# A wave-filter and feed-forward block on 8 cores: the first norm moved to ScalarE, and the filter's negacyclic half as three products of 256

## Chip, cores and metric

The kernel runs on the 8 cores of one Trainium2 chip. Each core gets two of the 16 sequences of the batch and works alone; nothing passes between cores. The metric is the device time in microseconds of the slowest core, the median of three runs.

## What is computed

The reference, cut to what matters (x is 16 x 2048 x 1024, float32):

```
h = layernorm(x) * (1 + ca) + sa
# filter: circular convolution over the 1024 features with an even spectrum
x1 = ifft(fft(h) * filt).real
bits = (x1 @ W_el + b_el > 0)                 # 24 bits of a token
corrected = golay(bits)                       # a syndrome of 12 bits, some bits flipped
x = x + ga * (x1 + corrected @ W_le + b_le)
h = layernorm(x) * (1 + cb) + sb
r = clip(layernorm(h) @ router_W.T + router_b, -10, 10)
phi, idx = top_k(softplus(r), 8)
Z = phi / (sum(phi) + 1e-6) * tanh(sum(phi))
dyn = sum_k (h . U[idx_k]) * Z_k * V[idx_k] * gamma      # U, V: 512 unit rows
static = gelu(h @ W1.T) @ W2.T                           # 1024 -> 4096 -> 1024
x = x + gb * (static + dyn)
```

The six modulation rows sa, ca, ga, sb, cb, gb come from silu(c) @ wmod, once for each sequence.

## The kernel before

The convolution is split by the symmetry of its length: sums and differences of the four quarters of the features give two cyclic parts of 256 (tensor `cab`) and one negacyclic part of 512 (tensor `nn`, a Toeplitz table of 896 columns). Tokens go in tiles of T = 256 (two halves g = 0, 1 of 128), 16 tiles (NT) a core. Matmul operands are bf16, sums float32 in eight PSUM banks: bA, bB, bC, bD are banks 0 to 3, banks 4 to 7 collect the output of a tile.

Each engine has its program, written out by hand in one order with semaphores. After a preparation (modulation rows, filter tables, router tables; tiles 0 and 1 are worked as a pair, tile 2 with them) the main loop runs over t = 2 to 15. In turn t TensorE does the feed-forward part of tile t (W1 in 16 pieces p of 256 hidden units, `pe_w1`, alternating between banks 2 and 3; W2 in four parts, `pe_w2`), and between them the first part of tile n = t + 1. In the loop its order is: `pe_lat(n)` (L826, the bits), W1 0 and 1, `pe_syn`, W1 2 and 3, `pe_ws`, W1 4 to 7, `pe_conv(n,0)`, W2 part 0, `pe_conv(n,1)`, W1 8 to 11, W2 part 1, W1 12 to 15, W2 part 2, `pe_route(n,0)`, half of W2 part 3, `pe_route(n,1)`, the other half, `pe_dyn(t)`.

ScalarE (`scalar_program`) does a GELU for each W1 piece (`a_gelu`), `a_qcopy(n,g)` (the right half of bA to `bsb`) behind each conv, `a_zt`, `a_h2t` (the transposed second norm, after its loads), `a_hlcopy` and `a_route` (exp, ln, tanh, with a table load on each side).

VectorE: `v_bits`, `v_x3` (output of the tile before), `v_syn`, `v_corr`, `v_z`, and then for tile n `v_x2(n,g)` (conv result out of bA and bB, gate, residual; its fourth operation releases `pq_c`, for which the next conv waits) and `v_h2half(n,g)` (statistics, reciprocal root by `v_rsqrt1`, second norm, 32 x 32 block transposes into `h2k`, signal `h2_c`). For tile m = t + 2 it does `v_norm1(m)`: four statistics, `v_rsqrt`, scaling to bf16 and block transposes into `xnb` (signal `xn_c`). Then `v_rstd`, `v_clip` (needs the router product), `v_uv(m)`: the modulation of `h1t`, eight operations of 256 columns (L1154), and four adds that build `uv` (signal `uv_c`), for which `pe_lat(m)` of the next turn waits; last `v_top`.

A full transpose is finished by a trip through HBM: SP's queue stores `xnb` to `xt_scr` (`h1_store`, L332) and loads it back into `h1t` in eight pieces (`h1_load`, L339); `ht_scr` does the same for the second norm. Between them stand the loads of W2 (`w2_load`, 512 KB each, four buffers), each waiting until TensorE has freed its buffer (`w2_free`). All of SP's transfers are issued in one order. GpSimd's queue stores the output and loads x of tile t + 2 (`x_load`), and in the preparation the weights.

## Time and profile before

| | |
|---|---|
| median of 3 runs | 1283.35 us (1282.63 to 1283.52) |
| span of the profiled execution, slowest core | 1284.6 us (cores 1275.0 to 1284.6) |
| mean granted TensorE clock of the cores | 0.972 to 0.991 |
| TensorE / VectorE / ScalarE / GpSimd busy | 1215.0 / 918.5 / 359.3 / 50.5 us |
| preparation, up to the loop's first turn | about 301 us |
| one turn of the loop, without waits | 70.49 us |

How to read it: a row of a timeline is a group of like instructions that follow each other on one engine: start, length, engine, line, operation, output and inputs with their shapes, count, and in brackets how long the engine was idle before it and what ended that. Ends of matmuls are modelled, so the distance between starts is the better measure. "Busy" is a share of time and not of use. Idle time of an engine that nobody waits for costs nothing.

### The profile page before, as it was taken

How to read it: one execution, taken by the hardware profiler on the slowest of the kernel's cores; microseconds unless marked ns; L12 is line 12 of the kernel's file. 1: busy time of each engine (PE TensorE's matmuls, PEld its weight loads, DVE VectorE, ACT ScalarE, POOL GpSimd, SP SyncE). 2: the span in 40 equal slices, each digit the busy share in tenths (PEclk: the TensorE clock that was granted, in tenths of full speed). 3: DMA queues.
4: the chain of work that ended last, by engine and by line, in shares of the span. 5: the costliest groups of instructions: out<-in, count | busy, mean ns of one | idle time of the engine just before them, and what ended most of it. 6: DMA issues, size and time to landing. Idle time of an engine off the chain costs nothing.

```text
span 1284.6 us, 23397 instructions; the slowest of 8 cores (1275.0 to 1284.6 us)
## 1 busy us (share of the span) xinstructions
PE 1215.0 (95%) x8023; PEld 754.5 (59%) x8023; DVE 918.5 (71%) x2044; ACT 359.3 (28%) x557; POOL 50.5 (4%) x98
## 2 busy tenths in 40 slices
PE   2678899999989999999999999999999999999998
PEld 0234645647566565756666665657566666656574
DVE  4567786866868777777868777777778687777421
ACT  1233433422132223222232323232232323232320
POOL 1001010000000000000000000000000000000000
PEclk9667999999989999999999999999999999999999
DMA  9989999584555557475595666575655556554534
GB/s 268 300 211 166 280 184 184 144 238 152 172 157 173 189 174 220 156 209 181 176 222 175 198 197 194 176 228 157 192 185 173 196 178 206 184 186 144 196 130 149
DMA packets 114439, 244.11 MB, mean 190 GB/s; under 512 B 27555, under 2 KB 58167, under 8 KB 112914
## 3 DMA queue, kind: packets, MB, share of 16 engines
q1 hardware_dynamic: 100016, 188.87, 47.1%
q0 software_dynamic: 13248, 53.16, 17.5%
q8 instruction: 66, 1.08, 0.4%
q10 hardware_dynamic: 1058, 0.58, 0.2%
q14 instruction: 51, 0.42, 0.1%
HBM read 219.94 MB, written 42.54 MB: 204 GB/s over the span
## 4 chain that ended last, share of the span: by engine, by line
PE 65%; DVE 16%; DMA 7%; DVEq 6%; issue 3%; ACT 1%; SPq 1%; ACTq 0%
PE ps L893 25%; PE ps L906 19%; DMA w1t<-wmod 4%; PE ps L879 3%; PE ps L876 3%; PE ps L640 3%; PE ps L930 2%; DMA h1t<-xt_scr 2%; PE ps L854 2%; PE ps L610 1%; DMA xt_scr<-xnb 1%; PE ps L826 1%; DVE xs L1198 1%; DVE tmp L1196 1%; DVE tmp L1224 1%
## 5 line engine op out<-in xcount | busy, mean ns | idle before, releaser
L893 PE MATMUL ps<-h2t,w1t 128*128 128x256 bf16 x3584 | 403.2, 273 | 0.0
L906 PE MATMUL ps<-w2r,hid 128*128 128x512 bf16 x1760 | 391.1, 379 | 0.0
L893 PEld LDWEIGHTS ps<-h2t,w1t 128*128 128x128 bf16 x3584 | 351.8, 98 | 48.1
L906 PEld LDWEIGHTS ps<-w2r,hid 128*128 128x128 bf16 x1760 | 172.1, 98 | 201.4
L1771 ACT ACTIVATE hid<-ps 128x512 bf16<-128x512 f32 x224 | 133.8, 597 | 380.2 <-PE ps L893 380.2
L782 PE MATMUL ps<-w1t,sil 128*4 128x256 f32 x384 | 37.5, 538 | 31.2 <-DMA w1t<-wmod 31.2
L876 PE MATMUL ps<-wgc,h2t 128*128 128x512 bf16 x256 | 61.1, 382 | 2.0 <-ACT h2t L1653 2.0
L610 PE MATMUL ps<-h2t,w1t 128*128 128x256 bf16 x512 | 59.6, 276 | 2.8 <-ACT h2t L1644 2.5
L879 PE MATMUL ps<-ut,h2t 128*128 128x512 bf16 x256 | 61.6, 384 | 0.0
L1653 ACT ACTIVATE h2t<-h2k 128x1024 bf16<-128x1024 bf16 x28 | 29.5, 1053 | 108.8 <-DMA h2k<-ht_scr 108.8
L1185 DVE TENSOR_TENSOR tmp<-ps,bsb 128x256 f32<-128x256 f32 x32 | 13.6, 425 | 61.3 <-ACT bsb L1746 58.6
L610 PEld LDWEIGHTS ps<-h2t,w1t 128*128 128x128 bf16 x512 | 50.1, 99 | 11.5 <-issue 4.1
L1754 ACT ACTIVATE hls<-ps 128x512 f32<-128x512 f32 x32 | 19.1, 597 | 126.3 <-PE ps L879 122.8
L1154 DVE TENSOR_SCALAR h1t<-h1t,sacol 128x256 bf16<-128x256 bf16 x120 | 32.1, 343 | 30.6 <-DMA h1t<-xt_scr 30.2
L1097 DVE BATCH_NORM_STATS2 st<-xs 128x6 f32<-128x512 f32 x64 | 39.5, 681 | 17.4 <-DMA xs<-x 14.4
L441 POOL DMA_DIRECT2D out<-xs x30 | 16.2, 542 | 899.2 <-DVE xs L1290 867.5
L1506 ACT ACT_TABLE_LOAD x38 | 48.8, 1283 | 8.5 <-issue 5.1
L1242 DVE SCALAR_TENSOR_TENSOR rsb<-ps,rst,cnrb 128x512 f32<-128x512 f32 x32 | 24.0, 750 | 36.7 <-PE ps L876 34.7
L1746 ACT ACTIVATE bsb<-ps 128x256 f32<-128x256 f32 x32 | 12.4, 387 | 125.2 <-PE ps L855 125.2
L930 PE MATMUL ps<-vg,zt 128*128 128x512 bf16 x208 | 47.0, 379 | 0.0
L876 PEld LDWEIGHTS ps<-wgc,h2t 128*128 128x128 bf16 x256 | 25.0, 98 | 32.6 <-issue 2.7
L879 PEld LDWEIGHTS ps<-ut,h2t 128*128 128x128 bf16 x256 | 25.4, 99 | 31.3 <-issue 1.9
(291 smaller groups left out, 1354.7 us busy)
## 6 DMA issues: line engine op xcount, KB each, us to landing
...
w2bf_scr<-w2r SPq DMA_DIRECT2D x16, 512.0 KB, 12.4
...
```

The lines of the kernel that those rows point to most:

```text
L610: mm = pe.matmul(psap[:, 2 + m % 2, T * j:T * (j + 1)], w1t[:, grp, c, o:o + 128], h2t[:, tile, c, :], start=(c == 0), stop=(c == 7))
L640: mm = pe.matmul(bS[tile][g], hid_of[tile][w][:, 4 * (i % 2) + c, 128 * g:128 * (g + 1)], w2v[:, k % 4, c, :], start=(i == 0 and c == 0), ...
L782: mm = pe.matmul(psap[32 * q:32 * q + 4, 4 + 2 * (piece % 2), 0:256], sil[:, 2 * u + j, :], wm_st[i % 6][:, E * j + 256 * q:E * j + 256 * ...
L876: mm = pe.matmul(b0, h2t[:, n % 2, c, tg], wgc[:, c, :], start=(c == 0), stop=(c == 7))
L879: mm = pe.matmul(b1, h2t[:, n % 2, c, tg], ut[:, c, :], start=(c == 0), stop=(c == 7))
L893: mm = pe.matmul(psap[:, 2 + p % 2, T * j:T * (j + 1)], w1t[:, grp, c, o:o + 128], h2t[:, t % 2, c, :], start=(c == 0), stop=(c == 7))
L906: mm = pe.matmul(bout[g][i % 2], hid[:, w % 2, 4 * (i // 2) + c, 128 * g:128 * (g + 1)], w2v[:, k % 4, c, :], start=(w == 0 and i < 2 and ...
L930: mm = pe.matmul(bout[g][h], zt[:, k, 128 * g:128 * (g + 1)], vg[:, k, 512 * h:512 * (h + 1)], start=False, stop=(k == 3))
L1097: v.bn_stats(st6[:, g, h, :], src(g)[:, 512 * h:512 * (h + 1)])
L1154: v.tensor_scalar(h1t[:, :, c, :], h1t[:, :, c, :], sacol[:, 8 + c, b:b + 1], sacol[:, c, b:b + 1], ALU.mult, ALU.add)
L1506: act.add_instruction(mybir.InstLoadActFuncSet(name=nc.get_next_instruction_name(), act_func_set_id=set_id, ins=[], outs=[]))
L1771: act.activation(hid[:, (p // 4) % 2, 2 * (p % 4):2 * (p % 4) + 2, :].rearrange("p a b -> p (a b)"), psap[:, 2 + p % 2, :], AF.Gelu).then_ ...
```

## The change

Two things are done, and the buffers and waits that they need.

1. The negacyclic product of 512 (four matmuls of 512 columns for each half) becomes three products of size 256, the first of them shared: K = (first + second half of the input) by one table, and two others; K is added to both halves of the result. `nn` becomes `nn3` (three tables of 384 columns, two of them made by VectorE in the preparation), `v_uv` makes the sum `vs`, K goes to bank 2 or 3 (`kbank`), ScalarE copies it to `ksb`, and `v_x2` adds it to both halves of bB.
2. The first norm of tile m = t + 2, from m = 4 on, goes to ScalarE: `a_xstats` (sum, mean, squares with accumulator) between the two `a_qcopy`, the reciprocal root on VectorE together with that of `v_h2half(n,1)`, `a_xnorm` behind GELU 15. VectorE keeps the block transposes (`v_xblocks`), now behind `v_rstd`. The modulation of `h1t` goes to ScalarE too (`a_mod`), between the two `a_hlcopy`.

`v_h2half` writes its natural-order result to a buffer of its own (`natb`) and no longer waits for the store of `xnb`. In the turn t = 2 `a_qcopy(3,0)` moves from behind GELU 8 to in front of it. Some semaphores of the preparation are merged, two small tensors lie inside `xnn`, and the scratch of descriptors for software DMAs is 8192 bytes. The core of the diff:

```diff
-    nc = bass.Bass("TRN2", target_bir_lowering=False)
+    nc = bass.Bass("TRN2", target_bir_lowering=False, dynamic_dma_scratch_size=8192)
...
@@ pe_pw1 (W1 of the pair)
+        if m == 1:
+            pe.wait_ge(S["k_c"], 4)
+        if m == 20:
+            pe.wait_ge(S["k_c"], 5)
+        if m == 24:
+            pe.wait_ge(S["k_c"], 6)
@@ pe_conv
+        if n == 2:
+            pe.wait_ge(S["gelu"], 19 if g == 0 else 23)
+        elif n >= 3:
+            pe.wait_ge(S["gelu"], 16 * (n - 1) + (11 if n == 3 and g else 7 + g))
+        for c in range(2):
+            mm = pe.matmul(psap[:, kbank(n, g), 0:256], vs[:, c, tg], nn3[:, 0, 128 * (1 - c):128 * (1 - c) + 256],
+                           start=(c == 0), stop=(c == 1))
+        mm.then_inc(S["k_mm"], 1)
...
-        for c in range(4):
-            pe.matmul(bB, uv[:, 4 + c, tg], nn[:, 128 * (3 - c):128 * (3 - c) + 512], start=(c == 0), stop=False)
+        for h in range(2):
+            for c in range(2):
+                pe.matmul(bB[:, 256 * h:256 * (h + 1)], uv[:, 6 - 2 * h + c, tg], nn3[:, 1 + h, 128 * (1 - c):128 * (1 - c) + 256],
+                          start=(h == 0 and c == 0), stop=False)
@@
+    def kbank(n, g):
+        return 3 if n == 1 or (g == 1 and n not in (2, 3)) else 2
@@ pe_w1
+        if t == 2 and p in (8, 12):
+            pe.wait_ge(S["k_c"], 7 if p == 8 else 8)
+        elif 2 < t < NT - 1 and p in (8, 9):
+            pe.wait_ge(S["k_c"], 2 * t + p - 5)
@@ vector_program
                 v_aggr(v, 2)
+                v_rstd(v, 2)
                 if m < NT:
-                    v_norm1(v, m)
-                v_rstd(v, 2)
+                    v_xblocks(v, m)
@@
+    def v_xblocks(v, m):
+        for g in range(2):
...
+            v.wait_ge(S["xnn_c"], 2 * (m - 4) + g + 1)
+            v_blocks(v, xnb[:, g, :], xnn[:, g, :], 8).then_inc(S["xn_c"], 1)
@@ v_uv
-            else:
-                v.wait_ge(S[f"h1t{g}"], 64 * (t - 3))
-        if t != 1:
+            elif g:
+                v.wait_ge(S["mod_c"], t - 3)
+        if t != 1 and t < 4:
...
+        v.tensor_tensor(vs[:], uv[:, 4:6, :], uv[:, 6:8, :], ALU.add)
@@ v_x2
+        v.wait_ge(S["k_c"], 2 * n + g + 1)
         v.wait_ge(S["q_c"], 2 * n + g + 1)
         v.drain()
+        for h in range(2):
+            kb = v.tensor_tensor(bB[:, 256 * h:256 * (h + 1)], bB[:, 256 * h:256 * (h + 1)], ksb[:], ALU.add)
+        kb.then_inc(S["kb_c"], 1)
@@ v_h2half
+        if g and 3 <= n < NT - 1:
+            mean, rstd = vq[:, 0:1], rr3[:, 0:1]
+            v.bn_aggr(vq[:, 0:2], st6[:, g, :, :])
+            v.wait_ge(S["xv_c"], n - 2)
+            v.drain()
+            v_rsqrt(v, rr3[:], vq[:, 1:4], [nw[:, j, 0:3] for j in range(3)], 1e-5)
+            v.tensor_tensor(nbx[:], xsm[:, 2:4], rr3[:, 1:3], ALU.mult).then_inc(S["rx_c"], 1)
@@ v_tables
-        v.tensor_copy(nn[:, 0:512], bC).then_inc(S["nn_c"], 1)
+        v.tensor_copy(nn3[:, 0, 0:256], bC[:, 256:512]).then_inc(S["nn_c"], 1)
+        v.wait_ge(S["nn_c"], 2)
+        v.drain()
+        v.scalar_tensor_tensor(nn3[:, 1, :], nn3[:, 0, :], -1.0, bD[:, 0:384], ALU.mult, ALU.subtract)
+        v.tensor_tensor(nn3[:, 2, :], bD[:, 0:384], nn3[:, 0, :], ALU.subtract).then_inc(S["nnd_c"], 1)
@@ scalar_program
+            if n < NT:
+                a_qcopy(act, n, 0)
             if n < NT and t > 2:
-                a_qcopy(act, n, 0)
+                if m < NT:
+                    a_xstats(act, m)
                 a_qcopy(act, n, 1)
...
             if t == 2:
+                a_xstats(act, m)
                 a_qcopy(act, n, 1)
...
             for p in range(12, 16):
                 a_gelu(act, t, p)
+            if m < NT:
+                a_xnorm(act, m)
             if n < NT:
                 a_h2t(act, n, 0)
                 a_h2t(act, n, 1)
                 a_hlcopy(act, n, 0)
+                if m < NT:
+                    a_mod(act, m)
                 a_hlcopy(act, n, 1)
@@
+    def a_xstats(act, m):
...
+        for g in range(2):
+            act.wait_ge(S[f"x_in{slot(m, g)}"], 16 * ((2 * m + g) // 6 + 1))
+            act.activation(xnn[:, g, :], xs[:, slot(m, g), :], AF.Copy, accum_out=xsm[:, g:g + 1])
+        act.drain()
+        act.activation(xsm[:, 2:4], xsm[:, 0:2], AF.Copy, scale=-1.0 / E)
+        act.drain()
+        for g in range(2):
+            act.activation(xnn[:, g, :], xs[:, slot(m, g), :], AF.Square, bias=xsm[:, 2 + g:3 + g], accum_out=xsm[:, 4 + g:5 + g])
...
+    def a_xnorm(act, m):
+        act.wait_ge(S["rx_c"], m - 3)
+        for g in range(2):
+            act.activation(xnn[:, g, :], xs[:, slot(m, g), :], AF.Identity, bias=nbx[:, g:g + 1],
+                           scale=rr3[:, 1 + g:2 + g]).then_inc(S["xnn_c"], 1)
+
+    def a_mod(act, m):
+        b = 1 + m // TPB
+        for g in range(2):
+            act.wait_ge(S[f"h1t{g}"], 64 * (m - 3))
+        for c in range(8):
+            op = act.activation(h1t[:, :, c, :], h1t[:, :, c, :], AF.Identity,
+                                bias=sacol[:, c, b:b + 1], scale=sacol[:, 8 + c, b:b + 1])
+        op.then_inc(S["mod_c"], 1)
@@ a_qcopy
+        act.wait_ge(S["k_mm"], 2 * n + g + 1)
+        if n or g:
+            act.wait_ge(S["kb_c"], 2 * n + g)
+        act.activation(ksb[:], psap[:, kbank(n, g), 0:256], AF.Copy).then_inc(S["k_c"], 1)
```

## Rows read from the trace of the kernel before

**Rows 1.** The page: engines' busy time; the chain that ended last.

```profile
PE 1215.0 (95%) x8023; PEld 754.5 (59%) x8023; DVE 918.5 (71%) x2044; ACT 359.3 (28%) x557; POOL 50.5 (4%) x98
...
PE 65%; DVE 16%; DMA 7%; DVEq 6%; issue 3%; ACT 1%; SPq 1%; ACTq 0%
```

**Rows 2.** Waits of TensorE: in total, how many, the longest.

```profile
PE ps L826 <- DVE uv L1164: 7.7, 5, 3.5
```

**Rows 3.** Busy time by stretch (length, busy of each engine, clock, DMA, GB/s).

```profile
442.46:512.95 70.49, 70.49 (x465) 45.22 (x463) 55.05 (x121) 19.53 (x29) 2.13 (x4) 1.00 0.61 187
...
584.26:656.40 72.14, 70.64 (x464) 45.14 (x463) 54.86 (x121) 19.53 (x29) 2.13 (x4) 1.00 0.63 183
```

**Rows 4.** Timeline of the turn from 939.31 us: conv of the first half.

```profile
953.34 0.60 PE L850 MATMUL ps<-cab,uv 128*128 128x256 bf16 x4
...
953.99 1.03 PE L854 MATMUL ps<-nn,uv 128*128 128x512 bf16 x4
...
955.07 7.07 PE L906 MATMUL ps<-w2r,hid 128*128 128x512 bf16 x32
```

**Rows 5.** The same turn's timeline: x2, ScalarE's copies, and the chain to uv.

```profile
955.93 0.42 DVE L1185 TENSOR_TENSOR tmp<-ps,bsb 128x256 f32<-128x256 f32 x1 [3.48 <-ACT bsb L1746]
956.27 0.42 DVE L1186 TENSOR_TENSOR tmp<-ps,bsb 128x256 f32<-128x256 f32 x1
...
957.52 0.69 DVE L1190 TENSOR_TENSOR tmp<-tmp,ps 128x512 f32<-128x512 f32 x1
...
964.03 0.38 ACT L1746 ACTIVATE bsb<-ps 128x256 f32<-128x256 f32 x1 [8.26 <-PE ps L855]
...
985.35 1.05 ACT L1653 ACTIVATE h2t<-h2k 128x1024 bf16<-128x1024 bf16 x1
...
991.50 1.89 PE L876 MATMUL ps<-wgc,h2t 128*128 128x512 bf16 x8
...
994.47 0.32 SPq L332 DMA_DIRECT2D xt_scr<-xnb  x1
...
995.42 5.37 SPq L339 DMA_DIRECT2D h1t<-xt_scr  x8
...
1003.67 2.14 DVE L1154 TENSOR_SCALAR h1t<-h1t,sacol 128x256 bf16<-128x256 bf16 x8 [2.00 <-DMA h1t<-xt_scr]
...
1008.76 1.04 PE L826 MATMUL ps<-uv,mwel 128*128 128x256 bf16 x8
```

**Rows 6.** ScalarE's groups by shape: count, busy us, mean ns, idle before.

```profile
L1762 ACT ACTIVATE rsb<-rsb,cst 128x1024 f32<-128x1024 f32 x16 | 18.4, 1148 | 1.4 <-issue 0.3
L1760 ACT ACTIVATE rsb<-rsb 128x1024 f32<-128x1024 f32 x16 | 16.9, 1057 | 0.9 <-DVE rsb L1244 0.8
...
L1746 ACT ACTIVATE bsb<-ps 128x256 f32<-128x256 f32 x32 | 12.4, 387 | 125.2 <-PE ps L855 125.2
...
L1637 ACT ACTIVATE h1t<-ps,sacol 128x128 bf16<-128x128 bf16 x16 | 5.7, 497 | 0.5 <-PE ps L673 0.5
...
L1620 ACT ACTIVATE ps<-vg 128x512 f32<-128x512 bf16 x8 | 4.8, 602 | 0.6
...
L1620 ACT ACTIVATION_READ_ACCUMULATOR ps<-vg 128x1 f32 x8 | 1.5, 186 | 0.0
```

**Rows 7.** Timeline of TensorE in and after the loop's first turn.

```profile
343.90 2.53 PE L876 MATMUL ps<-wgc,h2t 128*128 128x512 bf16 x8 [1.96 <-ACT h2t L1653]
...
366.54 1.87 PE L826 MATMUL ps<-uv,mwel 128*128 128x256 bf16 x8 [3.53 <-DVE uv L1164]
368.20 5.67 PE L893 MATMUL ps<-h2t,w1t 128*128 128x256 bf16 x32
```

**Rows 8.** Timelines of ScalarE and TensorE in the preparation.

```profile
91.30 0.48 ACT L1746 ACTIVATE bsb<-ps 128x256 f32<-128x256 f32 x1
...
138.80 0.61 PE L682 MATMUL ps<-idb,xnb 128*128 128x128 bf16 x8 [2.13 <-DVE xnb L1063]
...
258.62 1.89 PE L652 MATMUL ps<-vg,zk 128*128 128x512 bf16 x8 [0.34 <-DVE vg L1502]
```

More of the change, by code:

```diff
@@ L147, in build_nc @@
     nw = A("nw", [128, 3, 8], F32)
+    xnf = xnn.ap().bitcast(F32).rearrange("p a b -> p (a b)")
+    i4, cin = xnf[0:4, 0:132], xnf[:, 256:288].rearrange("p (a b) -> p a b", a=8)
+    xsm = A("xsm", [128, 6], F32)
+    vq = A("vq", [128, 4], F32)
+    rr3 = A("rr3", [128, 3], F32)
+    nbx = A("nbx", [128, 2], F32)
     phi = A("phi", [128, 2, 8], F32)
@@ L699, in pe_setup @@
         pe.wait_ge(S["h1_c"], 2)
-        pe.wait_ge(S["dvec_c"], 1)
+        pe.wait_ge(S["filt_c"], 2)
         pe.matmul(psap[0:32, 1, 0:4], onef[0:1, 0:32], d0[0:1, 36:40], start=True, stop=True).then_inc(S["dbc_mm"], 1)
         pe_unit(pe, 11)
-        pe.wait_ge(S["frfi_c"], 1)
+        pe.wait_ge(S["filt_c"], 4)
         pe.matmul(psap[0:32, 2, 0:64], dft[:, 0:32], tabs[:, 0:64], start=True, stop=False)
-        pe.matmul(psap[0:32, 2, 0:64], dft[:, 32:64], tabs[:, 64:128], start=False, stop=True).then_inc(S["a_mm"], 1)
-        pe.wait_ge(S["bb_c"], 1)
+        pe.matmul(psap[0:32, 2, 0:64], dft[:, 32:64], tabs[:, 64:128], start=False, stop=True).then_inc(S["tab_mm"], 1)
+        pe.wait_ge(S["filt_c"], 5)
         pe.matmul(psap[0:32, 3, 0:32], tabs[:, 0:32], dft[:, 64:96], start=True, stop=False)
@@ L713, in pe_setup @@
         pe.matmul(psap[0:32, 3, 96:128], tabs[:, 448:480], dft[:, 64:96], start=True, stop=False)
-        pe.matmul(psap[0:32, 3, 96:128], tabs[:, 480:512], dft[:, 96:128], start=False, stop=True).then_inc(S["w_mm"], 1)
+        pe.matmul(psap[0:32, 3, 96:128], tabs[:, 480:512], dft[:, 96:128], start=False, stop=True).then_inc(S["tab_mm"], 1)
         for i in range(12, 15):
@@ L756, in pe_tables @@
                                welb[:, 96 + 24 * m:120 + 24 * m], start=False, stop=(c == 3 and m == 3))
[L757 to L758 removed]
+        mm.then_inc(S["tab_mm"], 1)
+        pe.wait_ge(S["filt_c"], 6)
         pe.matmul(bC, jb[:], nnst[:, 0:512], start=True, stop=True)
[L760 removed]
+        pe.matmul(bD[:, 0:384], jb[:], nnst[:, 512:896], start=True, stop=True).then_inc(S["tab_mm"], 1)
         pe.wait_ge(S["mwt_c"], 1)
[L762 removed]
+        pe.matmul(psap[:, 1, 0:192], jb[:], mwt, start=True, stop=True).then_inc(S["tab_mm"], 1)
         pe.wait_ge(S["mwel_c"], 1)
         pe.matmul(bA[:, 0:384], jb[:], cabst[:, 0:384], start=True, stop=True)
[L765 removed]
+        pe.matmul(bB[:, 0:384], jb[:], cabst[:, 384:768], start=True, stop=True).then_inc(S["tab_mm"], 1)
         pe.wait_ge(S["nn_c"], 2)
@@ L1213, in v_h2half @@
         v.drain()
-        v.bn_aggr(mv[:, 1, g, :], st6[:, g, :, :])
-        v.drain()
-        v_rsqrt1(v, rst[:, 1, g:g + 1], mv[:, 1, g, 1:2], [nw[:, j, 0:1] for j in range(3)], 1e-5)
+        if g and 3 <= n < NT - 1:
[5 more added lines that the diff above has]
+            v.tensor_tensor(nbx[:], xsm[:, 2:4], rr3[:, 1:3], ALU.mult).then_inc(S["rx_c"], 1)
+        else:
+            mean, rstd = mv[:, 1, g, 0:1], rst[:, 1, g:g + 1]
+            v.bn_aggr(mv[:, 1, g, :], st6[:, g, :, :])
+            v.drain()
+            v_rsqrt1(v, rstd, mv[:, 1, g, 1:2], [nw[:, j, 0:1] for j in range(3)], 1e-5)
         if n == TPB and g == 0:
@@ L1219, in v_h2half @@
             v.wait_ge(S["bcsb_d"], 16)
-        if n < 4:
-            v.wait_ge(S["h1_mm"], 2 * n + 2)
-        else:
-            v.wait_ge(S[f"xst{g}"], 16 * (n - 3))
-        v.scalar_tensor_tensor(tmp[:], x, mv[:, 1, g, 0:1], bcg[:, 2, :], ALU.subtract, ALU.mult)
+        v.scalar_tensor_tensor(tmp[:], x, mean, bcg[:, 2, :], ALU.subtract, ALU.mult)
         v.drain()
-        v.scalar_tensor_tensor(nat, tmp[:], rst[:, 1, g:g + 1], bcg[:, 3, :], ALU.mult, ALU.add)
+        v.scalar_tensor_tensor(nat, tmp[:], rstd, bcg[:, 3, :], ALU.mult, ALU.add)
         if n == 2:
@@ L1522, in scalar_program @@
                 a_gelu(act, t, p)
-                if t == 2 and p == 8:
-                    a_qcopy(act, n, 0)
             if t == 2:
+                a_xstats(act, m)
                 a_qcopy(act, n, 1)
```

102 lines of the change are left out of this document (50 added, 52 removed).

## The prediction

> **What bounds the kernel.** I read the page first: TensorE is busy 95% of the span and holds 65% of the chain that ended last, VectorE 16% [rows 1]. That average hides three stages, so the next view is the table by stretch, one stretch for each turn of the main loop [rows 3]. From 442 us on, eight of the turns take 70.5 us and TensorE's busy time is the whole of it; four are longer (71.31, 72.14, 71.21, 70.73), the longest of them in the rows, with TensorE idle by up to 1.5 us, all at a granted clock of 1.00. ScalarE is busy 19.5 us of a turn and VectorE 55. So in the loop only two things count: TensorE's own work, and the few places where it waits. The list of waits [rows 2] puts one of them ahead: the latent matmul (L826) waits 7.7 us in five places for uv, the last step of a chain that runs through the store and load of h1t. Before 301 us it is another kernel: one-off preparation, where VectorE, ScalarE and TensorE hand small pieces to each other.
>
> **The matmuls of the filter.** The timeline of one conv half [rows 4] shows four 256-column products starting at 953.34, then wlp (512), then four 512-column products from 953.99 to 954.86, then wlq, until W2 starts at 955.07. That is 0.216 us for 512 columns and 0.109 for 256, with no gap in between. The change replaces 4 x 512 by 2 x 256 (K) and 4 x 256: 4 x 0.216 - 6 x 0.109 = 0.21 us saved in each half, 0.42 in each tile. 13 of the 16 tiles have their conv in the loop: 5.5 us. The other three lie in the preparation, below.
>
> **What that adds around it.** K goes to bank 2 or 3, which belong to W1. Its wait is for the GELU that last read that bank; that GELU is 0.60 us and follows a product that ended 1.7 us earlier, so the wait is over: nothing. Each half adds a 256-column copy on ScalarE (0.39, the bsb copy of [rows 6]) and two 256-wide adds on VectorE. A VectorE operation that writes PSUM is not in the trace; bounds are the start distance of the two 256-wide operations that read PSUM, 0.34, and their length 0.42 without overlap [rows 5]. I take 0.34, as the two stand next to each other: 0.69 a half. Before TensorE may start conv of the second half it needs pq_c; VectorE has that at 958.2 (957.52 + 0.69) and would have it near 958.7, against a start near 962, when W2 ends: hidden. The copy for W1 p=8 and 9 is done while the rest of the conv runs.
>
> **The statistics on ScalarE.** Between the two bsb copies ScalarE idles 8.26 us [rows 5]. Into this go two 1024-element copies and two squares, each with an accumulator read, and two tiny ones. From the rows: 1.05 for 1024 elements, 0.19 for the read, about 0.09 more with a pointer as bias (1.148 against 1.057), all [rows 6], 0.2 to 0.3 for a tiny one: 2 x 1.24 + 2 x 1.33 + 0.5 = 5.7 us. Behind them on ScalarE stand the K and bsb copies of the second half and GELU 8. They start 1 to 2 us before TensorE produces anything for them; W1 p=9, which waits for the K copy, has 3 us more. If the cover were gone (x of the tile lands later than about 957), it would cost what it is late beyond 3 us. The xnorm, 2 x 1.15 us behind GELU 15, sits in front of the h2t copy (985.35), which the router needs at 991.50: 3 us of room remain after it.
>
> **The chain to uv**, the one place with no slack [rows 5]. Before: VectorE's last statistic of half 1, norm1 of tile m (5.8 us up to the first of its transposes), store at 992.45 and 994.47, eight loads behind each other on SP's queue from 995.42, h1t complete at 1003.67, eight modulations started every 0.27 us (2.28), four adds (2.3), uv at 1008.25, L826 at 1008.76. TensorE itself was free then, so the slack is about 0.25 us.
> After, in this order. VectorE reaches the transposes later by 2 x 0.69 (adds) + 0.6 (the reciprocal root of three columns by the longer form: 2.70 instead of 2.20, and a product) - 0.21, so + 1.8, and earlier by norm1's statistics, root and scaling (984.57 to 991.07, and another 0.8 before the second transpose), but v_rstd (3.0) now stands ahead of them: first transpose -1.9, second -2.7 us. SP's queue, which holds w2 loads, the h2 load of half 1 (about 1.8 later, as it needs h2_c) and then these stores, still issues both stores by 992.2; eight loads at 0.43 each then start near 994.6, and h1t lands 2.7 us earlier, which is 2.3 against a TensorE that is 0.42 earlier.
> Then a_mod. Nearest row: 16 activations of 128 columns with the same two pointers in 5.70 us, 0.356 each [rows 6]; 128 more columns add 0.11 (a quarter of the step from 602 ns for 512 to 1057 for 1024), so 0.46 to 0.47 each, 3.7 us, and 0.1 to hand over. Bounds: 8 x 0.30 = 2.4 (256 elements without pointers, overlapped) and 8 x 0.60 = 4.8 (no overlap). The vs add (512 wide, 0.35) comes into the four adds. So after landing the path is 3.8 + 2.65 instead of 4.6 us: +1.9. Net the chain is earlier by 0.2 to 0.4 us against TensorE: it still just fits, and the waits that are there shrink a little instead of going. Four longer turns and the turn to 442 give back 0.2 each: 1 us. Range: all of the 3.3 us in these turns go (a_mod at 2.4), or 12 turns gain a wait of 0.8 each, 9.6 us (a_mod at 4.8).
> Behind a_mod on ScalarE wait hlcopy 1 and the route; tanh then ends at about the time when GELU 0 of the next turn is ready, and bits 1.5 us before the syndrome product: covered, with under 1 us left.
>
> **The first turn (301 to 372)** waits 3.53 us at L826 and then runs L826 and W1 at about half pace: 32 products take 5.7 us until 373.7 instead of 3.5, and L826 1.66 instead of 0.87, 2.8 us in all [rows 7]. That is the 1.2 GHz level after the idle time; the waits of 1.44 and 1.50 us at 441 and 655 were followed by full pace. Here bsb for half 0 no longer stands behind GELU 8, VectorE starts 2.5 us earlier, and the store comes 4 us earlier. With a_mod the wait falls to about 1.5. I take the 2.0 us and the full pace (2.8): 4.8 us; the lower bound is 2.0.
>
> **The preparation loses.** v_tables gains two 384-wide operations from PSUM (0.5 each, less 0.25 for a smaller copy): 0.75 us before L826 of tile 0, which waits 0.8 us for VectorE already. Conv (0,0) runs at the low level and gives 0.42 back. Then ScalarE is the bound (bsb 1 follows h1mod with no idle time [rows 8]): the K copy 0.38 passes on. At tile 1 both x2 halves (1.4) lie ahead of h2apply, for which TensorE waits 2.13 us at 138.8 [rows 8]. Sum at 141 us: +1.3 (0.5 to 2.5). Tile 2: x2 twice and less 0.21 delays vg, for which TensorE waits at 258.62 [rows 8]: +1.2. Together +2.5, with the savings of these three tiles inside.
>
> **Sum.** -5.5 (13 tiles) - 1.0 (waits in the loop) - 4.8 (first turn) + 2.5 = -8.8. The smaller scratch for descriptors concerns GpSimd's queue; no row prices it: 0, between 0 and +2, as the queue's loads in the preparation wait for TensorE, not the other way round. The profiled execution has a span of 1284.6, 1.25 above the median of the runs, 1283.35. 1283.35 - 8.8 = 1274.5; with the unfavourable side of the scratch and of the clock in mind I say 1275.
>
> **Rivals.**
> (a) 0.58: as above, 1275, own range 1271 to 1279.
> (b) 0.15, the chain to uv gets clear slack: a_mod near 2.4 us. All 3.3 us of loop waits and 1.5 more in the first turn go: 1271 and below, to 1268. For it: 19.5 us of ScalarE in 70; against it: the row with the two pointers.
> (c) 0.12, ScalarE is too slow for the modulation, slower than before. The place is L826 of each turn, the price is what a_mod and its hand-over need beyond my 3.8 us. From 0.5 us more on, each of 12 turns waits; at 0.9 more the saving of 0.42 is used up; at 2 us more the wait passes 1.96, the length after which [rows 7] show the low level at 343.90. With 1.0 us lost a turn: 1283.35 + 12 x (1.0 - 0.42) + 2.5 for the preparation = 1293, the first turn gaining nothing; with the low level it is past 1300. For it: eight short operations, each with a fixed cost; against it: even unoverlapped they cost 4.8.
> The Trainium skill, ScalarE: Activation LUTs, Rules for kernel authors, says to put add and mul on VectorE and not on ScalarE, as VectorE is up to about three times faster in bf16. By that rule this move loses. The trace agrees on the operation (0.27 against 0.36 for half the columns) and says that it counts only where the chain has no slack.
> (d) 0.15, the gain is made but given back in the preparation and in a wait for the K copy: the first turn keeps its low level (+2.8) and the preparation loses 5 (+2.5): 1274.5 + 5.3 = 1280, and up to 1283 with 0.2 a turn at the K copy. That a 256-column product isn't half of a 512 one would end there too; [rows 4] speak against it.
>
> **Numbers.** Faster by over 0.2% (below 1280.8): (a), (b) and a third of (d), 0.78. Within 0.2%, about what a measurement of this kernel can tell from no change: 0.11. Slower: 0.11. The range from 1268 to 1283 leaves out (c) and the tail of (b).
>
> **What would show it.** Turns from 800 us on at 70.07 us with TensorE busy throughout (the conv right); a turn at 70.49 or more disproves it. h1t's modulation group on ScalarE with a mean near 600 ns and starts 0.46 apart. L826's wait for uv: 3 to 5 us in all, in the turn at 366 about 1.5 with full pace after. The chain at 141 us and 259 us: +1.3 and +2.5. I am wrong if TensorE waits in each turn (L826, or W1 p=9 for the K copy), or if the preparation shifts by over 4 us.

## The result, and the profile after

The changed kernel takes 1290.37 us (median of 6 runs) against 1283.06 us for the kernel before on the same chip: a ratio of 1.0046, 95% interval 1.0033 to 1.0058. By that ratio it is slower by 0.46%, where 1275 was forecast, and it lies outside the range. Two of the six executions (1388.8 and 1400.7 us) fell in a slower state of the chip, so the ratios, and all times from here on, are of the undisturbed executions alone, whose median here is 1289.6. The profiled execution took 1288.97 us, its slowest core 1287.8 (the cores 1278.5 to 1287.8).

The page of the changed kernel first: busy time by engine, the chain that ended last, and two groups (busy us, mean ns of one, idle before).

```profile
PE 1206.4 (94%) x8087; PEld 759.8 (59%) x8087; DVE 852.8 (66%) x1838; ACT 502.2 (39%) x829; POOL 50.5 (4%) x98
...
PE 48%; DVE 23%; DMA 11%; DVEq 8%; issue 5%; ACT 4%; SPq 2%; ACTq 1%
...
L1614 ACT ACTIVATE h1t<-h1t,sacol 128x256 bf16<-128x256 bf16 x96 | 48.4, 587 | 81.2 <-DMA h1t<-xt_scr 81.2
...
L1220 DVE TENSOR_TENSOR ps<-ps,ksb 128x256 f32<-128x256 f32 x64 | 24.4, 427 | 50.3 <-ACT bsb L1831 46.5
```

Against [rows 1] TensorE works 8.6 us less and VectorE 66 us less. All of that, and more, is given back as waiting: TensorE's share of the chain fell from 65% to 48%. Its waits, in total, how many, the longest:

```profile
PE ps L843 <- DVE uv L1197: 11.8, 9, 4.2
PE ps L766 <- DMA h2k<-ext_scr: 4.3, 1, 4.3
PE ps L698 <- DVE xnb L1097: 3.2, 2, 2.1
...
PE ps L906 <- ACT h2t L1734: 2.4, 1, 2.4
```

The first line answers to [rows 2]: the wait for `uv` (now L843) did not shrink from 7.7 us in 5 places; it grew to 11.8 in 9. Two turns of the table by stretch (length, busy time of PE, PEld, DVE, ACT and POOL, clock, DMA share, GB/s):

```profile
585.66:655.73 70.07, 70.07 (x466) 45.60 (x467) 48.81 (x101) 31.76 (x52) 2.15 (x4) 1.00 0.58 181
...
1010.67:1082.78 72.11, 70.23 (x467) 45.54 (x467) 48.77 (x101) 31.25 (x52) 2.14 (x4) 1.00 0.58 183
```

A turn without waits is 70.07 us instead of 70.49 [rows 3]: the filter's saving is there to the hundredth. But only one turn from 443 us on is like that; most of the others end with TensorE idle ahead of L843. The chain to `uv` in the turn with the longest such wait of the later turns, SP's queue, then ScalarE, VectorE and TensorE, each from its timeline:

```profile
1061.71 2.37 DVE L1175 STREAM_TRANSPOSE xnb<-xnn 128x1024 bf16<-128x1024 bf16 x2 [0.21 <-issue]
...
1063.10 0.34 SPq L340 DMA_DIRECT2D xt_scr<-xnb  x1
1063.52 0.39 SPq L385 DMA_DIRECT2D w2r<-w2bf_scr  x1
1064.22 0.32 SPq L340 DMA_DIRECT2D xt_scr<-xnb  x1
1064.63 0.44 SPq L385 DMA_DIRECT2D w2r<-w2bf_scr  x1
1067.15 5.81 SPq L347 DMA_DIRECT2D h1t<-xt_scr  x8
...
1075.69 4.03 ACT L1614 ACTIVATE h1t<-h1t,sacol 128x256 bf16<-128x256 bf16 x8 [7.86 <-DMA h1t<-xt_scr]
...
1079.90 0.69 DVE L1191 TENSOR_TENSOR uv<-h1t 128x1024 bf16<-128x1024 bf16 x1 [6.26 <-ACT h1t L1614]
...
1082.11 0.42 DVE L1197 TENSOR_TENSOR uv<-h1t 128x512 bf16<-128x512 bf16 x1
...
1082.78 1.03 PE L843 MATMUL ps<-uv,mwel 128*128 128x256 bf16 x8 [1.88 <-DVE uv L1197]
```

R is the start of the router product of the first half, 1063.47 here. Read against [rows 5] (R = 991.50): the stores are issued at R - 0.4 and R + 0.7 instead of R + 1.0 and R + 3.0, as forecast. Yet the modulation can start at R + 12.2 in both (this is the latest landing of the changed kernel's turns; the means follow). From there it takes 6.8 us to the end of `uv` instead of 4.6. TensorE, when nothing holds it, starts L843 at R + 17.26.

All turns of the loop from t = 3 on, read in this way from the timelines of each run's slowest core (11 turns each; us behind R; "landing" is the start of the modulation, mean and extremes; "to uv" is from there to the end of `uv`; "store lands after" is the median time from issue to landing over both stores of a turn):

| kernel | first store | store lands after | landing | to uv | waits for uv over 0.1 us, sum |
|---|---|---|---|---|---|
| before | +1.2 | 2.9 | 12.7 (11.8 to 14.1) | 4.6 | 4, 4.2 us |
| after | -0.45 | 5.1 | 10.9 (9.6 to 12.2) | 6.85 | 8, 7.6 us |
| e1 modulation on VectorE | -0.4 | 5.0 | 10.8 (10.2 to 11.2) | 4.9 | none |
| e2 vs late | -0.4 | 5.1 | 10.9 (9.5 to 12.2) | 6.5 | 6, 4.1 |
| e3 W2 15 behind | -0.4 | 3.9 | 10.8 (9.5 to 12.2) | 6.85 | 3, 0.9 |
| e4 norm on VectorE | +2.8 | 2.8 | 13.9 (12.8 to 15.5) | 4.9 | 11, 17.9 |
| e5 old product | -1.9 | 5.9 | 10.3 (9.4 to 11.7) | 6.5 | 3, 1.3 |
| e6 stores early | -1.7 | 6.3 | 10.4 (9.7 to 12.0) | 6.85 | 4, 3.6 |
| e7 vector, early, vs late | -1.7 | 6.5 | 11.0 (10.1 to 11.7) | 4.55 | none |
| e8 statistics only, old product | -2.0 | 6.5 | 10.2 (10.0 to 10.9) | 4.55 | none |
| e9 modulation shared | -0.4 | 5.1 | 10.6 (10.0 to 11.2) | 4.85 | none |
| e10 smaller scratch alone | +1.2 | 3.0 | 12.2 (10.9 to 14.5) | 4.6 | 3, 2.6 |
| e11 less W2 traffic | -0.4 | 3.5 | 9.4 (7.9 to 10.7) | 6.85 | 2, 0.6 |
| e12 = e7 again | -1.7 | 6.8 | 11.0 (10.1 to 11.4) | 4.6 | none |

Where the modulation is on VectorE its start can also be VectorE's own, behind the clip of the second half, so e1, e7, e8 and e12 give upper bounds of the landing.

On average, then, the landing did come earlier, by 1.8 us (12.7 to 10.9), but the path behind it grew by 2.25, so `uv` ends 0.5 us later against the route. Where the time of the whole kernel went, by stage, as the mean of all 8 cores of the two profiled executions, with the forecast split in the same way (rounded):

| stage | forecast | measured |
|---|---|---|
| preparation, to the loop's first latent product | +2.5 | +2.4 |
| turns t = 2 and 3 | -5.8 | -0.7 |
| ten turns, t = 4 to 13 | -5.0 | +2.0 |
| turns t = 14 and 15 and the end | -0.4 | -0.2 |
| sum | -8.8 | +3.4 |

In the ten turns the waits for `uv` went from 1.1 us in all to 6.3, more than the 4.2 us that the product saves there. The slowest core, which the metric takes, lost more than the mean of the cores: it is another core in each execution, and 0.46% is 5.9 us.

### The profile page after: what moved, and what is told of

Read it like the earlier page. It is cut to its first block, busy times and chain, and to the rows that moved or that the text cites. A ratio compares the mean times of both kernels' runs of the same rounds, so it can differ in the third digit from the quotient of the medians.

```text
span 1287.8 us, 23670 instructions; the slowest of 8 cores (1278.5 to 1287.8 us)
## 1 busy us (share of the span) xinstructions
PE 1206.4 (94%) x8087; PEld 759.8 (59%) x8087; DVE 852.8 (66%) x1838; ACT 502.2 (39%) x829; POOL 50.5 (4%) x98
## 4 chain that ended last, share of the span: by engine, by line
PE 48%; DVE 23%; DMA 11%; DVEq 8%; issue 5%; ACT 4%; SPq 2%; ACTq 1%
PE ps L927 20%; PE ps L940 10%; DMA xt_scr<-xnb 4%; DMA w1t<-wmod 4%; PE ps L654 3%; ACT h1t L1614 2%; DMA h1t<-xt_scr 2%; DVE xs L1235 2%; DVE tmp L1233 2%; DVE h2k L1175 2%; DVEq L1273 2%; PE ps L909 2%; PE ps L906 2%; PE ps L624 1%; PE ps L843 1%
## 5 line engine op out<-in xcount | busy, mean ns | idle before, releaser
L1614 ACT ACTIVATE h1t<-h1t,sacol 128x256 bf16<-128x256 bf16 x96 | 48.4, 587 | 81.2 <-DMA h1t<-xt_scr 81.2
L1220 DVE TENSOR_TENSOR ps<-ps,ksb 128x256 f32<-128x256 f32 x64 | 24.4, 427 | 50.3 <-ACT bsb L1831 46.5
L624 PEld LDWEIGHTS ps<-h2t,w1t 128*128 128x128 bf16 x512 | 50.6, 100 | 11.7 <-issue 4.2
L1191 DVE TENSOR_TENSOR uv<-h1t 128x1024 bf16<-128x1024 bf16 x16 | 11.1, 692 | 63.2 <-ACT h1t L1614 62.9
L799 PEld LDWEIGHTS ps<-w1t,sil 128*4 128x4 f32 x384 | 9.9, 98 | 54.5 <-issue 51.0
L1233 DVE TENSOR_TENSOR tmp<-tmp,bcg 128x1024 f32<-128x1024 f32 x32 | 39.2, 1225 | 3.0
```

The costliest lines, as they stand in the source:

```text
L624: mm = pe.matmul(psap[:, 2 + m % 2, T * j:T * (j + 1)], w1t[:, grp, c, o:o + 128], h2t[:, tile, c, :], start=(c == 0), stop=(c == 7))
L799: mm = pe.matmul(psap[32 * q:32 * q + 4, 4 + 2 * (piece % 2), 0:256], sil[:, 2 * u + j, :], wm_st[i % 6][:, E * j + 256 * q:E * j + 256 * ...
L1233: v.tensor_tensor(tmp[:], tmp[:], bcg[:, 0, :], ALU.mult)
L1614: op = act.activation(h1t[:, :, c, :], h1t[:, :, c, :], AF.Identity, bias=sacol[:, c, b:b + 1], scale=sacol[:, 8 + c, b:b + 1])
```

## The experiments

Theory A says that the modulation on ScalarE, which stands between the landing and `uv`, is the loss, because the landing did not come earlier by as much. The rival B on the landing says that it doesn't follow the stores: the W2 traffic in front and beside it sets it. The runs take the change apart and then test B. The two don't exclude each other. Ratios are to the kernel before on the same chip.

**e1, the modulation back on VectorE**, all else as changed.

```diff
                 a_hlcopy(act, n, 0)
-                if m < NT:
-                    a_mod(act, m)
                 a_hlcopy(act, n, 1)
...
-            elif g:
-                v.wait_ge(S["mod_c"], t - 3)
-        if t != 1 and t < 4:
+            else:
+                v.wait_ge(S[f"h1t{g}"], 64 * (t - 3))
+        if t != 1:
```

> The changed kernel with one part undone: the modulation of h1t is on VectorE again for every tile, a_mod is gone; statistics and xnorm stay on ScalarE. Theory A (the modulation on ScalarE makes the path from h1t's landing to uv about 2 us longer, 4.0 + 0.2 us in place of 2.3, while h1t lands no earlier, and this is what the loop loses): the wait of the latent matmul for uv falls from 11.8 us in 9 places to under 5 us, nearly all of it in the loop's first turn, turns take 70.07 us, and the time is 6 to 9 us below the changed kernel, near 1282. Rival B (h1t's transfers are later than they were, whoever modulates): the waits in the loop stay above 0.5 us in most turns and the time falls by under 3 us. Rival C (the preparation and the K product's extra work are the loss): no change within 2 us.

Measured: 1276.11 us, ratio 0.9942 (0.9926 to 0.9958). By the ratios this one of the moves costs some 13 us, where 6 to 9 were expected, and without it the change is faster than the kernel before by 0.6%. All turns from t = 3 on are 70.07 on the slowest core. As the mean of the cores the gain is 12.4 us: 7.6 in the ten turns t = 4 to 13, 0.5 in the preparation, and 4.2 in the first two turns (64.0 and 70.1 us against 66.2 and 72.1). Of these 4.2 the wait for `uv` behind the first turn is 2.4 (3.84 to 1.45 us). Most of the rest is TensorE's clock: in the kernel after, 7 of the 8 cores run L843 or the 32 W1 products behind that wait at less than full pace, with e1 none does.

**e2, the add of `vs` behind the last step of `uv`.**

```diff
-        v.tensor_tensor(vs[:], uv[:, 4:6, :], uv[:, 6:8, :], ALU.add)
...
                         ALU.subtract).then_inc(S["uv_c"], 1)
+        v.tensor_tensor(vs[:], uv[:, 4:6, :], uv[:, 6:8, :], ALU.add)
```

> The changed kernel, the add that makes vs moved from the front of the four adds of v_uv to behind the signal uv_c (conv needs it only 25 us later). Theory A: the path to uv is 0.35 us shorter, so each turn that waits gains 0.35: 9 turns, 3 us less. If the path to uv were not the limit, no change.

Measured: 1284.1, ratio 1.0009 (0.9995 to 1.0022). The path shortens by 0.34 us, the waits fall from 8 to 6 and the time by some 5 us, where 3 were expected. This is the dose between nothing and e1: the turns stand so near the threshold that a third of a microsecond on the path changes the wait of most of them.

**e3, SP's queue reordered**: the second store ahead of W2 piece 14, the loads of `h1t` ahead of piece 15.

```diff
                     h1_store(sp, m, 0)
+                    h1_store(sp, m, 1)
                 w2_load(sp, k + 14)
                 if m < NT:
-                    h1_store(sp, m, 1)
-                w2_load(sp, k + 15)
-                if m < NT:
                     h1_load(sp, m)
+                w2_load(sp, k + 15)
```

> The changed kernel, SP's order alone changed: both stores of xnb ahead of the load of W2 piece 14, and the load of W2 piece 15 behind the eight loads of h1t. Rival B (h1t lands late because stores and loads share the DMA engines with the two W2 loads issued next to them): h1t lands 1.5 to 3 us earlier in each turn, its waits vanish and the time falls by 6 to 10 us, unless W2 piece 15 is then late, which would show as a wait of W2's last part. Theory A alone (landing is set by when the stores are issued): h1t lands at most 0.5 us earlier and the time falls by under 3 us.

Measured: 1288.0, ratio 1.0035 (1.0019 to 1.0052). B's forecast failed here: `h1t` was to land 1.5 to 3 us earlier, and it lands at R + 10.8 against R + 10.9. The second store does land earlier (R + 4.5 against R + 6.2), but the loads start with the landing of the first, which still has W2 piece 13 in front of it (R + 3.9 against R + 4.1), and the last of the eight is issued at R + 7.6 against R + 7.9. `uv` ends only 0.15 us earlier. Most waits for it are gone because TensorE now waits elsewhere first; its list of waits has a new line, the W2 product (L939) waiting for the piece that was put back:

```profile
PE ps L939 <- DMA w2r<-w2bf_scr: 7.0, 8, 2.0
...
PE ps L842 <- DVE uv L1196: 3.2, 2, 2.7
```

So this order doesn't tell what holds the landing; it shows that a piece which is put behind the loads comes too late.

**e4, the K product alone**: statistics, scaling and modulation of the first norm on VectorE in the old order (`v_norm1` ahead of `v_rstd`; `a_xstats`, `a_xnorm` and `a_mod` removed).

```diff
                 v_aggr(v, 2)
+                if m < NT:
+                    v_norm1(v, m)
                 v_rstd(v, 2)
-                if m < NT:
-                    v_xblocks(v, m)
```

> The K product alone: statistics, scaling and modulation of the first norm are on VectorE as before, in the order of before; conv in three products, the adds of K and the tables as changed. Theory A: VectorE's chain is as before plus 1.4 us of K adds and 0.35 for vs, less 0.42 on TensorE's side; the loop had 0.25 us of slack, so every turn waits about 1.5 us: 70.07 + 1.2 to 1.5, that is 12 to 18 us above before, about 1297, if the landing follows the stores. If the landing does not follow the stores (rival B), the added 1.4 us of VectorE costs little and the time is within 5 us of before.

Measured: 1300.8, ratio 1.0133 (1.0112 to 1.0153). The K product's adds, 1.4 us on VectorE, push the stores 1.6 us back against the route, the landing comes 1.2 us later, every turn waits for `uv` (17.9 us), and turns take 71.6 to 74.0 us. So the product that saves TensorE 0.42 us a tile costs more than it brings, unless VectorE is relieved at the same time. Here the first store lands in 2.3 us: piece 13 has landed, at R + 2.4, before it is issued at R + 2.8.

**e5 and e8, the old product** (four times 512 columns, one table, no K copy, no adds) with the whole norm move (e5), and with the statistics and scaling alone, modulation on VectorE (e8). The diff of e5; e8 has that of e1 too.

```diff
-        for c in range(2):
-            mm = pe.matmul(psap[:, kbank(n, g), 0:256], vs[:, c, tg], nn3[:, 0, 128 * (1 - c):128 * (1 - c) + 256],
...
-        for h in range(2):
-            for c in range(2):
-                pe.matmul(bB[:, 256 * h:256 * (h + 1)], uv[:, 6 - 2 * h + c, tg], nn3[:, 1 + h, 128 * (1 - c):128 * (1 - c) + 256],
+        for c in range(4):
+            pe.matmul(bB, uv[:, 4 + c, tg], nn[:, 128 * (3 - c):128 * (3 - c) + 512], start=(c == 0), stop=False)
...
-        for h in range(2):
-            kb = v.tensor_tensor(bB[:, 256 * h:256 * (h + 1)], bB[:, 256 * h:256 * (h + 1)], ksb[:], ALU.add)
```

> The whole norm move (statistics, scaling and modulation on ScalarE), but the old filter product (four products of 512 columns, one table of 896 columns, no K copy, no adds). Theory A (what costs is the modulation behind the landing, 2.2 us longer than on VectorE, against a landing that is only 1.3 us earlier than before; the K product's adds of 1.4 us also hold the stores back): stores stand 1.4 us earlier against the route than in the changed kernel, the latent matmul 0.4 later, so most waits for uv go; turns of 70.49 with one or two longer, preparation as before: 1279 to 1284. Rival B (the landing is set by the W2 loads in front of it in the queue and not by the store): landing stays near 11 us behind the route's start, uv at 17.8, against 17.7 where TensorE is ready: waits of 0.2 to 1 in half of the turns, 1284 to 1288.

> Only the statistics and the scaling of the first norm on ScalarE; modulation on VectorE and the old filter product. Theory A: no waits for uv in the loop, turns of 70.49 instead of 70.07 (13 x 0.42 = 5.5 more than with the new product), the preparation as in the kernel before (3.3 less): 1276.1 + 5.5 - 3.3 = 1278.3, between 1276 and 1281. If the product itself saves nothing at the end, this is at or below 1276.

Measured: e5 1284.2, ratio 1.0005 (0.9992 to 1.0018); e8 1277.9, ratio 0.9962 (0.9948 to 0.9975). With e1 and the kernel after they make a square of ratios:

| | modulation on VectorE | modulation on ScalarE |
|---|---|---|
| old product | 0.9962 (e8) | 1.0005 (e5) |
| K product | 0.9942 (e1) | 1.0046 (after) |

In e5 the stores stand 1.4 us earlier than after, as expected, but the landing comes only 0.6 earlier. With the modulation on VectorE, the K product brings 2.6 us by the ratios, about the 5.5 less what the preparation takes (below), but the intervals of the two overlap, so the times alone don't show this gain; the turns of 70.07 against 70.49 do. With the modulation on ScalarE, the same product costs 5.3. The move of the modulation costs 5.5 us with the old product and 13 with the new.

**e6, stores earlier.** The block transposes ahead of the reciprocal root.

```diff
                 v_aggr(v, 2)
-                v_rstd(v, 2)
                 if m < NT:
                     v_xblocks(v, m)
+                v_rstd(v, 2)
```

> The changed kernel with the block transposes of tile m put ahead of the reciprocal root for the router norm on VectorE, so that both stores can be issued up to 3 us earlier. If the landing follows the store (A), it comes at 8 to 9 us behind the route's start instead of 10 to 12, no wait for uv is left in the loop but the first: 1276 to 1279. If the landing is set by SP's queue and the W2 data ahead (B), the stores are issued at most 1 us earlier and the landing stays at 10 to 11.5: 1286 to 1290.

Measured: 1285.6, ratio 1.0017 (1.0005 to 1.0028). The landing, R + 10.4, lies in the 10 to 11.5 that B forecast and not at A's 8 to 9; the stores' issue and the time lie a little beyond B's bounds. SP's queue in one turn (R = 1062.5):

```profile
1060.81 0.34 SPq L340 DMA_DIRECT2D xt_scr<-xnb  x1
1061.23 0.38 SPq L385 DMA_DIRECT2D w2r<-w2bf_scr  x1
1061.77 0.32 SPq L340 DMA_DIRECT2D xt_scr<-xnb  x1
1062.69 0.41 SPq L385 DMA_DIRECT2D w2r<-w2bf_scr  x1
1066.65 4.46 SPq L347 DMA_DIRECT2D h1t<-xt_scr  x8
```

The stores are issued 1.3 us earlier than in the kernel after and take 6.3 us instead of 5.1, so that the loads start at the same point, R + 4.3 against R + 4.2 on average, and the landing moves by 0.5. The times from issue to landing over the loop, both stores, in the view of its line, before, after, and in e6:

```profile
DMA to landing us min/median/max: 2.1/2.9/6.0
```
```profile
DMA to landing us min/median/max: 4.0/5.1/6.0
```
```profile
DMA to landing us min/median/max: 5.3/6.3/7.4
```

**e11, less traffic.** Of the W2 pieces 13 to 15 only half is loaded.

```diff
     def w2_load(sp, k):
...
+        if k >= 32 and l in (13, 14, 15):
+            sp.dma_start(out=w2r[:, k % 4, 0, :],
+                         in_=AP(w2s_h, 256 * E * l, [[2 * E, 128], [1, E]])).then_inc(S[f"w2_d{k % 4}"], 16)
+            return
```

> The changed kernel, but of the W2 pieces 13, 14 and 15 of each turn from t = 3 on only the first half is loaded (256 KB less each; the second half of the slot keeps an older piece, so the W2 product of these pieces is left partly uncomputed in effect; all matmuls still run). The stores of xnb, the loads of h1t and all engines' work stay. If the landing is set by the W2 traffic around it (B), 0.75 MB less at some 300 GB/s is up to 2.5 us less: landing at 8.5 to 10.3 us behind the route's start, stores landing in 3 us instead of 5, waits for uv under 2 us in the loop, 1277 to 1281. If the traffic is not the cause, the landing stays at 10 to 12 and the time at 1290.

The kernel then leaves out a part of the W2 product's new data. Measured: 1280.42, one execution and no ratio, so the trace decides. The stores are issued at the same point and land in 3.5 us instead of 5.1, the loads start at R + 2.6 instead of + 4.2, the landing is 1.5 us earlier, and the waits for `uv` from t = 3 on fall from 7.6 to 0.6 us, with the modulation still on ScalarE. B holds here: with less W2 data in front of them the stores land earlier, and so does `h1t`.

**e9, the modulation shared**: blocks 0 to 3 on ScalarE, 4 to 7 on VectorE at the same time.

```diff
-        for c in range(8):
+        for c in range(4):
             op = act.activation(h1t[:, :, c, :], h1t[:, :, c, :], AF.Identity,
...
-        if t != 1 and t < 4:
-            for c in range(8):
+        if t != 1:
+            for c in range(0 if t < 4 else 4, 8):
```

> The changed kernel with the modulation shared: columns of blocks 0 to 3 on ScalarE, of blocks 4 to 7 on VectorE at the same time. The path from landing to uv is then 4 x 0.49 + 0.2 + 3.0 = about 5.1 us, against 6.8 with all eight on ScalarE and 4.9 with all on VectorE. If the length of this path is what costs (A), the landing at 10 to 12 us behind the route's start ends at 15.1 to 17.1, under the 17.26 at which TensorE is ready: no wait in the loop, 1276 to 1279. If the loss lies in something else that ScalarE's share brings (its queue, the route's copies behind it), at least half of the loss stays: 1283 or more.

Measured: 1275.40, ratio 0.9939 (0.9919 to 0.9958). Its ScalarE and VectorE in one turn:

```profile
1063.24 2.07 ACT L1616 ACTIVATE h1t<-h1t,sacol 128x256 bf16<-128x256 bf16 x4 [6.83 <-DMA h1t<-xt_scr]
1063.25 1.12 DVE L1186 TENSOR_SCALAR h1t<-h1t,sacol 128x256 bf16<-128x256 bf16 x4 [1.04 <-DMA h1t<-xt_scr]
```

ScalarE keeps half of the work and the loss is gone. What counts is the length of the path from the landing to `uv`, and not that ScalarE takes part; e11 has all eight modulations on ScalarE and nearly no waits either.

**e7 and e12, the candidate for the best version**: e1, e2 and e6 in one. Edits as there.

> Modulation back on VectorE, vs behind uv's last step, transposes ahead of the reciprocal root: the candidate for the best version. With the modulation on VectorE alone the loop already ran without waits for uv (1276.1), so both theories give nothing more in the loop; only the first turn, with its wait of 1.3 us at 369, can gain 0.4 to 1.3. Expected 1275, between 1274 and 1277.

> The same kernel as the candidate for the best version (modulation on VectorE, vs behind uv's last step, transposes ahead of the reciprocal root), in more rounds: 1275.0, ratio to the kernel before 0.9936 within 0.001.

Measured: 1275.02, ratio 0.9936 (0.9916 to 0.9955), and again 1275.3, ratio 0.9935 (0.9917 to 0.9952). It beats both kernels; e1, e7 and e9 can't be told apart by these runs. The one wait for `uv` that is left is that of the first turn (2.1 and 0.7 us).

**e10, the smaller scratch** alone in the kernel before.

```diff
-    nc = bass.Bass("TRN2", target_bir_lowering=False)
+    nc = bass.Bass("TRN2", target_bir_lowering=False, dynamic_dma_scratch_size=8192)
```

> The kernel before with the descriptor scratch of 8192 alone. The prediction priced it at 0: ratio 1.000 within 0.002, so 1281 to 1286. If it is a part of the loss, it would be 2 us or more.

Measured: 1283.6, ratio 0.9998 (0.9986 to 1.0010). No part of the loss.

## Where the prediction was right, and which steps failed

**The matmuls of the filter: right.** 0.42 us a tile, turns of 70.07.

**What that adds around it: right where it was priced, and short on what hangs behind it.** The K copy is hidden. The two adds that write PSUM are 427 ns each and start 0.33 us apart (two in 0.76), 0.34 was taken. Their 1.4 us on VectorE do pass on to the stores (e5 against after: 1.4).

**The statistics on ScalarE: right.** They took 5.3 us (5.7 forecast), the two scalings 2.4, and no matmul of the loop waited for the K copy.

**The chain to uv: wrong, at "eight loads at 0.43 each then start near 994.6, and h1t lands 2.7 us earlier".** The stores came where they were forecast (the terms listed in that step add up to -1.7 and -2.5, not -1.9 and -2.7, which is small). The step carried their gain through the transfer as if the transfer had a fixed time. It does not here. The loads, forecast to start at R + 3.5 (994.6, with the route 0.42 us earlier), start at R + 4.2 on average, and R + 4.5 before. The landing, forecast 2.3 us earlier against the route than R + 12.2, that is at R + 9.9, came at R + 10.9 on average. Half of this 1.0 us lies in the choice of the turn: R + 12.2 was read in one turn, while the mean of the kernel before is R + 12.7, so that the landing gained 1.8 us and not 2.3.

What holds the stores can be read from SP's queue. One turn of the kernel before (R = 1061.99):

```profile
1059.36 0.38 SPq L377 DMA_DIRECT2D w2r<-w2bf_scr  x1
1062.94 0.34 SPq L332 DMA_DIRECT2D xt_scr<-xnb  x1
1063.37 0.39 SPq L377 DMA_DIRECT2D w2r<-w2bf_scr  x1
1064.96 0.32 SPq L332 DMA_DIRECT2D xt_scr<-xnb  x1
1065.37 0.39 SPq L377 DMA_DIRECT2D w2r<-w2bf_scr  x1
```

These are W2 piece 13, the first store, piece 14, the second store, piece 15. Piece 13 is issued at R - 2.0 to R - 2.6 on average in every kernel, however early or late the stores are; pieces 14 and 15 stand behind the stores and move with them, from R + 1.6 and R + 3.6 to R + 0.0 and R + 1.4 (means of the 11 turns). So the stores not only moved up to piece 13, they drew the other two along. In the kernel after, each store lands 0.7 us behind the W2 piece issued ahead of it, in every turn (0.5 to 0.9): the first at R + 4.1 behind piece 13 at R + 3.4, the second at R + 6.2 behind piece 14 at R + 5.5. In e6, with both stores issued 1.3 us earlier, they land at R + 4.2 and R + 6.2. Before, they landed at R + 3.6 and R + 7.4. The first store's gain of 1.6 us at issue was lost whole (it landed 0.5 us later), the second's of 2.4 us shrank to 1.1. Two stretches of 2 us from the stores' issue on, before and after (columns as above, clock, DMA share, GB/s at the end):

```profile
1062.00:1064.00 2.00, 2.00 (x11) 0.94 (x10) 1.92 (x3) 0.41 (x1) 0.00 (x0) 1.00 0.77 290
1064.00:1066.00 2.00, 2.00 (x11) 0.91 (x10) 1.62 (x8) 0.90 (x2) 0.00 (x0) 1.00 0.35 99
```
```profile
1063.00:1065.00 2.00, 2.00 (x11) 0.90 (x10) 1.09 (x1) 0.53 (x1) 0.00 (x0) 1.00 0.95 313
1065.00:1067.00 2.00, 2.00 (x11) 0.94 (x10) 1.18 (x2) 0.52 (x1) 0.00 (x0) 1.00 0.90 274
```

The DMA engines were at 0.77 and 0.35 there before and at 0.95 and 0.90 after. The sign stood in the kernel before too: its store took from 2.1 to 6.0 us, and I took one turn's value. The Trainium skill, DMA: Bandwidth & Descriptors, Queues, rings and completion order, says that the transfers issued by SP share one ring on each of the 16 DMA engines, which take descriptors in ring order. The trace agrees with what follows from that: a store issued behind a W2 piece lands 0.7 us behind it, which takes 6.3 us from its issue in e6, and 3.5 in e11, where piece 13 is half as large.

**The term a_mod: mis-sized a little.** 3.7 us and 0.1 to hand over were forecast; it measured 4.03 and 0.2: eight starts 0.49 us apart and a last one of 0.58. The quarter of a step between two larger shapes was too small for the pitch (0.46 taken). With the adds (2.6) the path is 6.85 against a forecast 6.45. The Trainium skill, ScalarE: Activation LUTs, What ACT_TABLE_LOAD costs, gives 186 ns + 0.833 ns for each element of a row and 93 for each pointer operand, and an overlap of 93 for operations back to back. By estimate that is 585 ns, 492 apart; the trace has 584 and 492.

The two together are 1.0 + 0.4 = 1.4 us. `uv` ends at R + 17.8 instead of the forecast R + 16.35, and to start L843 at R + 17.26 TensorE needs it by about R + 17.0: it waits in 8 of 11 turns. The forecast -1.0 for the loop's waits became + 3.4 (7.6 against 4.2) on the slowest cores, and about + 5 as the mean of the cores.

**The first turn: wrong by the same step, and its gain did not come at all.** The store did come 4.0 us earlier (R + 3.9 instead of R + 7.9). But the landing came only 1.7 earlier (R + 16.1 instead of R + 17.8), and the longer path took more than that: the wait was 4.15 us, not 1.5, against 3.53 before. The low level [rows 7] didn't go either. L843 itself ran at full pace (0.87 us to the next product), but then the granted clock was low (the last line is of the table by stretch: clock, DMA share, GB/s at its end):

```profile
371.83 1.03 PE L843 MATMUL ps<-uv,mwel 128*128 128x256 bf16 x8 [4.15 <-DVE uv L1197]
372.70 5.32 PE L927 MATMUL ps<-h2t,w1t 128*128 128x256 bf16 x32
...
371.80:375.80 4.00, 3.97 (x24) 3.01 (x25) 2.69 (x6) 2.53 (x3) 0.00 (x0) 0.65 0.02 4
```

The 32 products took 5.3 us instead of 3.66, at a granted clock of 0.65 over these 4 us. On 7 of the 8 cores the pace was low in this place, before and after alike. So of the 4.8 us neither the 2.0 nor the 2.8 came; as the mean of the cores, the first two turns gave 0.7 us, less than the filter's own saving of 0.84 in them. With the modulation on VectorE they give 4.9 (e1: 64.0 + 70.1 against 66.1 + 72.9), the wait is 1.45 us and no core has the low pace there.

**The preparation: right in kind, a little short in size.** The forecast was + 2.5. From the matmul that waits for `ext_scr` (L749, now L766) to the one at 258.62 [rows 8] it was 189.9 us on the profiled core before and is 193.2 now: + 3.3. These are its two places now:

```profile
138.01 0.61 PE L698 MATMUL ps<-idb,xnb 128*128 128x128 bf16 x8 [1.07 <-DVE xnb L1097]
140.74 0.89 PE L698 MATMUL ps<-idb,xnb 128*128 128x128 bf16 x8 [2.13 <-DVE xnb L1097]
...
262.78 1.89 PE L666 MATMUL ps<-vg,zk 128*128 128x512 bf16 x8 [1.53 <-DVE vg L1548]
```

The wait for vg grew by 1.2 as forecast (1.53 against 0.34). Up to the step at 141 us it is + 1.1, counted from L766, against a forecast 1.3; between there and the wait for vg another 1.0 was lost that the forecast did not have, and its place was not traced. Over all cores the first latent product of the loop starts at 301.7 in five kernels with the K product (after, e1, e7, e9, e11) and at 298.7 in the four without (before, e5, e8, e10) (means of each kernel's 8 cores, averaged): + 3.0. That is 55% of the 5.5 us that the product saves.

**The rivals.** What came is close to (c): its place, L843, its "first turn gaining nothing", and roughly its time (1293 forecast, 1289.6 measured). Its price was put on a_mod alone, "what a_mod and its hand-over need beyond my 3.8 us. From 0.5 us more on". That needed 0.4 more; the rest came from the landing, which none of the rivals doubted, so that the nearness of the number is partly luck. (b) would have needed a path as short as that of e1. The rule of the Trainium skill that was weighed there (ScalarE: Activation LUTs, Rules for kernel authors), to put add and mul on VectorE, came out right for the modulation: with it there the same change is 0.6% faster than the kernel before (e1). For the scaling of x, also a mul and an add but ahead of the stores, it did not: together with the statistics it paid on ScalarE (e8, 0.4% faster than before).

Not settled: in e11 the landing came 1.5 us earlier though the loads were issued 1.5 us earlier and had less beside them, so what limits the eight small loads themselves was not isolated; nor why a wait of 2 to 5 us is followed by the low pace on most cores and not on all (with 3.79 us before it, core 1 of the kernel before kept full pace).
